# Broadcast normalising, a side chain on unnormalised rows, and new orders in a decoder-layer kernel

## The diff under test

It has these parts. The four scalings of the probabilities by the reciprocal sums become one operation with a broadcast operand. The first two norms are no longer applied: since LayerNorm does not see a scale, TensorE transposes the raw sums, the scale reaches the next norm as its eps (`carried`, `spread`), the means are taken out by centred feed-forward weights (`weight_means`, `centre_weights`), and the gate's exponentials get the scale. The rotary tables are stored once and read as broadcasts. Loads, the cross attention, the split of the second half of x, the side pieces and the work behind the last unit get another order.

```diff
             load_qk(1)
-            load_v(0)
             sp.dma_start(mask[:, :], score_mask).then_inc(mask_in, 16)
             sp.dma_start(ident_pad[:, :], identity).then_inc(mask_in, 16)
+            load_v(0)
             load_qk(2)
-            sp.dma_start(x_second, x_T[:, :, PAIR:2 * PAIR]).then_inc(xT2_in, 16)
...
+            def weight_means():
+
+                pe.wait_ge(zeroed, 4)
+                pe.wait_ge(own_added, 2)
+                for k in range(KT):
+                    mm = pe.matmul(bank_o[:, 0:FW], average[:, :], ffn_w[:, k, :], start=(k == 0), stop=(k == KT - 1))
+                mm.then_inc(mean_ready, 1)
             def x1_transposes(part):
-                pe.wait_ge(x1_done, end(part))
+                pe.wait_ge(x1_summed, end(part))
...
# TensorE, between(p)
-                if p in (5, 7, 9, 11):
-                    cross_energy((p - 5) // 2)
+                if p < BATCH:
+                    cross_energy(p)
+                if p == 17:
+                    weight_means()
...
# TensorE, behind the last unit
             attend(UNITS - 1)
+            pe.wait_ge(q_scaled, UNITS)
+            feed_forward(B1)
             out_project(UNITS - 2)
             out_project(UNITS - 1)
...
# VectorE, normalise(u)
-                for b in range(2):
-                    for c in range(2):
-                        part = probs[:, u % 2, b, c * S0:(c + 1) * S0]
-                        last = dve.tensor_scalar(part, part, rinv[:, 2 * b + c:2 * b + c + 1], None, ALU.mult)
-                last.then_inc(probs_done, 1)
+                blocks = probs[:, u % 2, :, :].rearrange("p b (c n) -> p (b c) n", c=2)
+                dve.tensor_tensor(blocks, blocks, rinv[:, :].unsqueeze(2).to_broadcast([P, 4, S0]),
+                                  ALU.mult).then_inc(probs_done, 1)
...
# VectorE, the loop over units
             for p in range(UNITS):
                 mask_and_max(p)
+                if p == 0:
+                    k_scale(1)
                 if p >= 2:
                     head_low(p - 2)
-                normalise(p)
                 between(p)
                 if p + 2 < UNITS:
                     q_scale(p + 2)
+                normalise(p)
+                if p + 2 < UNITS:
                     k_scale(p + 2)
 
             head_low(UNITS - 2)
-            ln3_sums(B1)
             head_low(UNITS - 1)
...
-            norm_apply(0, T4, acc[:, 4, :], x1_done)
...
# ScalarE, the loop over units: exps(p) comes ahead of the weights' high halves
                 first_in(p)
+                exps(p)
+                copy_values(p)
+                between(p)
+                if p >= 1:
+                    copy_probs(p - 1)
                 if p + 3 < UNITS:
                     weight_high(p + 3)
                 if p % 2 and (p - 1) // 2 < GROUPS:
                     o_high((p - 1) // 2)
                 if p % 2 == 0 and p // 2 + 1 < GROUPS:
                     v_high(p // 2 + 1)
-                exps(p)
-                copy_values(p)
-                if p == 2:
+                if p == 5:
                     act.wait_ge(xT2_in, 16)
                     act.activation(x_hi[:, :, PAIR:2 * PAIR], x_second, ACT.Copy).then_inc(x2hi_done, 1)
...
# ScalarE, behind the last unit
             head_high(UNITS - 2)
             copy_probs(UNITS - 1)
-            norm_apply(2, B1, in_rows, x3_done_act)
             head_high(UNITS - 1)
+            copy_fed(B1)
             for part in (T4, T5, T6, T7):
                 copy_x1T(part)
+            for part in (T4, T5, T6, T7):
+                copy_mixed(part)
...
# GpSimd
+                if norm == 0:
+                    pool.tensor_scalar(carried[:, 0, i:z], moments[:, 0, i:z, 1], EPS, EPS, ALU.add,
+                                       ALU.mult).then_inc(ln_carried, 1)
+                    return
```

More of the change, by code:

```diff
@@ L173, in build @@
         ln_moments = [sem(f"ln_moments{i}") for i in range(3)]
-        ln_stats, ln_veps = sem("ln_stats"), sem("ln_veps")
+        ln_stats, ln_carried, ln_spread = sem("ln_stats"), sem("ln_carried"), sem("ln_spread")
         ln_rstd = [sem(f"ln_rstd{i}") for i in range(3)]
[L176 to L179, removed]
+        ln_shift = sem("ln_shift")
+        x1T_ready, x1T_copied = sem("x1T_ready"), sem("x1T_copied")
+        xm_ready, x2_summed, x2T_ready, x2T_copied = (
+            sem(n) for n in ("xm_ready", "x2_summed", "x2T_ready", "x2T_copied"))
+        mean_ready, centred = sem("mean_ready"), sem("centred")
         own_added, ff_ready, ff_copied, lmax_done, lexp_done, gate_step, lora_done = (
@@ L258, in _ @@
                     load_o(p // 2)
+                if p == 6:
+                    sp.dma_start(ffn_w[:, :, :], ffn_T).then_inc(ffn_in, 16)
+                    sp.dma_start(lora_b[:, :], lora_bT).then_inc(ffn_in, 16)
+                    sp.dma_start(tri[:, :], below).then_inc(ffn_in, 16)
+                if p == 8:
+                    sp.wait_ge(xproj_ready, 4)
+                    sp.wait_ge(x2lo_done, 1)
+                    sp.dma_start(acc[:, :, :], x_nat).then_inc(nat_in, 16)
             for part, done, count in ((B0, x3_done_act, 2), (B1, x3_done_act, 4), (T4, x3_done_act, 5),
@@ L427, in cross_mix @@
                     for k in range(KT):
-                        mm = pe.matmul(bank_b[i][:, m * DM:(m + 1) * DM], x1_T(part)[:, k, m * P:(m + 1) * P],
+                        mm = pe.matmul(bank_mix.get(i, bank_b[i])[:, m * DM:(m + 1) * DM], x1_T(part)[:, k, m * P:(m + 1) * P],
                                        mix_T[:, i // 2, k, :], start=(k == 0), stop=(k == KT - 1))
@@ L493, in between @@
                 if p == 25:
-                    gates(B0)
+                    lora_transposes(B0)
                 if p == 26:
+                    feed_forward(B0)
+                if p == 27:
                     x2_transposes(B1)
-                if p == 27:
+                if p == 28:
                     gates(B1)
[L499 to L503, removed]
+                if p == 31:
                     lora_transposes(B1)
-                if p == 31:
-                    feed_forward(B1)
             def bank_o_free(p):
[L510 to L513, removed]
+                if p < BATCH:
+                    pe.wait_ge(energy_copied, p + 1)
+                if p in (6, 8, 10, 12):
+                    pe.wait_ge(mix_copied, (p - 6) // 2 + 1)
+                if p == 17:
+                    pe.wait_ge(centred, 1)
+                if p == 19:
+                    pe.wait_ge(x1T_copied, end(B0))
                 if p == 20:
-                    pe.wait_ge(x1T_copied, end(B0))
+                    pe.wait_ge(x2_summed, end(B0))
                 if p == 21:
-                    pe.wait_ge(x2_summed, end(B0))
+                    pe.wait_ge(x2T_copied, end(B0))
                 if p == 22:
+                    pe.wait_ge(ff_copied, end(B0))
+                if p == 23:
                     pe.wait_ge(x1T_copied, end(B1))
-                if p == 23:
-                    pe.wait_ge(x2T_copied, end(B0))
                 if p == 24:
@@ L524, in bank_o_free @@
                 if p == 25:
-                    pe.wait_ge(ff_copied, end(B0))
+                    pe.wait_ge(lT_copied, end(B0))
                 if p == 26:
+                    pe.wait_ge(x3_summed, end(B0))
+                if p == 27:
                     pe.wait_ge(x2T_copied, end(B1))
-                if p == 27:
+                if p == 28:
                     pe.wait_ge(ff_copied, end(B1))
[L530 to L534, removed]
+                if p == 31:
                     pe.wait_ge(lT_copied, end(B1))
-                if p == 31:
-                    pe.wait_ge(x3_summed, end(B1))
             first_projections()
-            cross_project(0)
-            cross_project(1)
+            for n in range(4):
+                cross_project(n)
             q_project(1)
             k_project(1)
-            cross_project(2)
-            cross_project(3)
             pe.wait_ge(mask_in, 32)
@@ L610, in rotate, with both, table @@
                 h = HD // 2
-                dve.tensor_tensor(rope[:, n, :], src[:, :], cosT[:, :], ALU.mult)
-                dve.tensor_tensor(rope[0:h, n + 1, :], src[h:HD, :], sinT[h:HD, :], ALU.mult)
-                return dve.tensor_tensor(rope[h:HD, n + 1, :], src[0:h, :], sinT[0:h, :], ALU.mult)
+                def both(rows):
+                    return rows.rearrange("p (b n) -> p b n", b=2)
+                def table(rows):
+                    return rows.unsqueeze(1).to_broadcast([rows.shape[0], 2, SEQ])
+                dve.tensor_tensor(both(rope[:, n, :]), both(src[:, :]), table(cosT[:, :]), ALU.mult)
+                dve.tensor_tensor(both(rope[0:h, n + 1, :]), both(src[h:HD, :]), table(sinT[h:HD, :]), ALU.mult)
+                return dve.tensor_tensor(both(rope[h:HD, n + 1, :]), both(src[0:h, :]), table(sinT[0:h, :]), ALU.mult)
             def q_scale(u):
```

(168 more changed lines are left out.)

156 lines of the change are left out of this document (61 added, 95 removed).

## What the kernel has to compute

```python
# attention, 16 heads of 128, window 64
q, k, v = heads(x @ w_qkv.T); q, k = _rope(q, k)
att = softmax(where(valid, q @ k.T / sqrt(128), -inf))
x = _layernorm(x + (att @ v) @ w_o.T)
# cross mixing of columns: attention over ctx (4, 256, 128)
query, key = ctx @ Wq.T + bq, ctx @ Wk.T + bk
attention = softmax(query @ key.T)                  # (4, 256, 256)
x = _layernorm(x + einsum('bln,bmn->blm', x, attention))
# feed forward: dense 256x256, 8 experts of rank 16, the best two
probs = softmax(x @ gate_w.T); cw = top-2 of probs, divided by their sum
t = (x @ A_w) * cw
x = _layernorm(x + x @ weight.T + 16 * (t @ B_w))
```

## The kernel as it stood

| | |
|---|---|
| median of 3 runs | 347.81 us (347.65 to 348.18) |
| profiled execution, its own time | 347.41 us |
| its span, first to last instruction | 345.5 us |
| busy in the span | PE 315.5 (91%), DVE 269.8 (78%), ACT 173.3 (50%), POOL 164.2 (48%) |
| PE busy in 0 to 20, 20 to 40, 40 to 60 us | 13.15, 15.98, 16.31 us; granted clock 1.00, 0.91, 0.91 |
| PE busy in 60 to 300 us | 236.95 of 240 us |
| PE busy in 300 to 320, 320 to 346 us | 16.27, 16.87 us; granted clock 1.00, 0.91 |

### Profiler output for the unedited kernel

The page is one execution under the profiler, slowest core; times in us unless marked ns, Lnnn a source line. Parts: engine busy times, 40 slices in busy tenths (PEclk is TensorE's granted clock), DMA queues, the critical chain, the costliest instruction groups (busy, mean ns, idle before and its releaser), DMA issues.

```text
span 345.5 us, 6424 instructions
## 1 busy us (share of the span) xinstructions
PE 315.5 (91%) x2112; PEld 276.4 (80%) x2112; DVE 269.8 (78%) x852; ACT 173.3 (50%) x545; POOL 164.2 (48%) x169
## 2 busy tenths in 40 slices
PE   2996859999999999989999999999999999887793
PEld 1575758989888888879999989999899999777571
DVE  3748888888888888888888887787688886632684
ACT  2363644555574655646444465565355554553141
POOL 1575665555554555545544456464254441401424
PEclk9999898999999999999999999999999999999899
DMA  6961211121222120011011101010111000000001
GB/s 234 308 207 66 62 35 63 61 64 61 64 62 63 61 64 30 22 41 35 31 42 42 37 26 33 8 32 30 32 31 33 1 2 1 2 30 31 2 0 62
DMA packets 9809, 18.22 MB, mean 53 GB/s; under 512 B 1200, under 2 KB 2224, under 8 KB 9648
## 3 DMA queue, kind: packets, MB, share of 16 engines
q1 hardware_dynamic: 9776, 17.81, 16.0%
HBM read 16.75 MB, written 1.05 MB: 52 GB/s over the span
## 4 chain that ended last, share of the span: by engine, by line
PE 52%; DVE 22%; issue 11%; ACT 9%; POOL 3%; DMA 2%; SPq 0%; POOLq 0%; DVEq 0%; ACTq 0%
PE bank_v L270 8%; PE bank_y L270 8%; PE bank_q L270 8%; PE bank_k L270 7%; ACT probs L889 6%; DVE rope L611 5%; DVE probs L640 5%; DVE rope L613 4%; PE bank_o L362 4%; PE bank_s L339 3%; PE bank_o L364 2%; PE bank_s L333 2%; DVE rope L612 2%; DMA rope<-x_T_dram 1%; PE bank_t L350 1%
## 5 line engine op out<-in xcount | busy, mean ns | idle before, releaser
L1095 POOL TENSOR_TENSOR qr<-rope 128x512 f32<-128x512 f32 x32 | 41.0, 1282 | 101.9 <-DVE rope L613 101.9
L889 ACT ACTIVATE probs<-masked,nmin 128x128 f32<-128x128 f32 x128 | 49.9, 391 | 44.5 <-issue 36.3
L879 ACT ACTIVATE head_hi<-bank_o 128x512 fp32r<-128x512 f32 x32 | 19.1, 597 | 73.5 <-PE bank_o L364 73.5
L1095 POOL TENSOR_TENSOR kr<-rope 128x512 f32<-128x512 f32 x32 | 41.5, 1296 | 26.1 <-DVE rope L613 26.1
L640 DVE TENSOR_SCALAR probs<-probs,rinv 128x128 f32<-128x128 f32 x128 | 46.3, 423 | 1.1
L1079 POOL TENSOR_TENSOR qk_lo<-stage,qk_hi 128x512 fp32r<-128x512 f32 x32 | 41.1, 1283 | 9.3 <-ACT qk_hi L853 9.3
L270 PE MATMUL bank_v<-v_hi,x_hi 128*128 128x256 f32 x128 | 39.4, 308 | 0.2 <-ACT vals L897 0.2
L270 PE MATMUL bank_y<-o_hi,head_hi 128*128 128x256 f32 x128 | 36.5, 285 | 2.2 <-DVE head_lo L645 2.2
L270 PE MATMUL bank_v<-v_hi,x_lo 128*128 128x256 f32 x128 | 36.3, 284 | 0.0
L270 PE MATMUL bank_y<-o_lo,head_hi 128*128 128x256 f32 x128 | 36.2, 283 | 0.0
L270 PE MATMUL bank_y<-o_hi,head_lo 128*128 128x256 f32 x128 | 36.2, 283 | 0.0
(11 more groups left out here) (178 smaller groups left out, 909.7 us busy)
## 6 DMA issues: line engine op xcount, KB each, us to landing
stage<-w_qk_dram SPq DMA_DIRECT2D x32, 256.0 KB, 2.9
stage<-w_v_dram SPq DMA_DIRECT2D x8, 256.0 KB, 3.0
stage<-w_o_dram SPq DMA_DIRECT2D x8, 256.0 KB, 3.0
acc<-x_nat_dram SPq DMA_DIRECT2D x1, 1024.0 KB, 8.0
rope<-x_T_dram SPq DMA_DIRECT2D x2, 256.0 KB, 4.2
acc<-ctx_T_dram SPq DMA_DIRECT2D x1, 512.0 KB, 6.0
energy<-x_T_dram SPq DMA_DIRECT2D x1, 512.0 KB, 6.3
out_dram<-acc SPq DMA_DIRECT2D x2, 256.0 KB, 2.5
```

What stands on the lines that cost most here:

```text
L879: act.activation(head_hi[:, u % 4, :], bank_o[:, :], ACT.Copy).then_inc(head_hi_done, 1)
L889: last = act.activation(probs[:, u % 2, b, o], masked[:, b, o], ACT.Exp, bias=nmin[:, b, c:c + 1], scale=-1.0, accum_out=rsum[:, 2 * b + c ...
L1095: pool.tensor_tensor(dst[:, u % 2, :], rope[:, n, :], rope[:, n + 1, :], ALU.add).then_inc(rotated, 1)
```

## Measured

Slower: a run takes 4.5% more time than it did.

The changed kernel takes 363.29 us (363.11 to 364.36), against 347.95 us for the kernel before in the same comparison: a ratio of 1.0448 (95% interval 1.0426 to 1.047), 15.3 us slower. Its profiled execution took 363.33 us, with a span of 361.3 us.

A forecast was written before the change was run, and what follows sets the result against it. TensorE was taken to bound 60 to 300 us, chains of dependent steps the start and end. 5 - 1.3 + 4 + 3.5 = 11 us less of 347.8, rounded down a little to 337.5 us, range 332 to 342.

The forecast's parts named there:

- TensorE is the limit of the middle: Between 60 and 300 us TensorE idles only 3 us of 240, so VectorE's saved 1.0 us a unit stays off the path.
- The other side: New order makes TensorE wait about 0.4 us in each of 32 units; with no start gain about 349 us; slower: chance 0.06.
- one operation over 128x512 takes about 0.69 us: Normalising on VectorE: four scalings at 423 ns make 1.7 us a unit; one operation should take about 0.69 us.
- the start gains 5 us: First 60 us, TensorE idle 14.6: shorter VectorE chain, earlier exponentials, later x split and cross energies filling holes save 5 us.
- The wait of 4.5 us: In the start, a TensorE wait taken as one for the first probabilities, from a VectorE chain that the change shortens.
- the weight means cost about 1.3 us: In the middle, two added matmuls for the weight means cost about 1.3 us; 256-wide fp32 ones take 0.43 us each.
- the end gains 4 and 3.5 us: From head_lo to output projection about 4 us less; from there to the last statistics about 3.5 of 18 us less.

## Afterwards

### Why the prediction was wrong

The forecast was 337.5 us, about 10 us less than before and with a chance of 0.92 for faster; the kernel took 363.29 us and is 15.3 us slower.

**The main cause.** In VectorE's queue the change puts normalising of unit p between the q and the k scaling of unit p+2. That makes it part of a ring of dependences: q projection on TensorE, q scaling, normalising, k scaling, masking and head_lo (the low half of the attention's output) on VectorE, then transposes and the next q projection on TensorE. The ring takes 9.72 us in a plain unit of the changed kernel, while TensorE's own matmuls of such a unit take 8.39 us. With normalising alone put back ahead of the side piece and the q scaling the changed kernel takes 331.53 us: that one place costs 31.8 us, and all else in the change together gains 16.4 us on 347.95. The broadcast multiplication, alone in the kernel before, gains 10.0 us; how the rest divides between the unnormalised side chain and the other orders is not shown. Moving normalising alone in the kernel before makes that one 380.29 us. Both directions agree, so this is shown and not only argued. That the q and k scalings were pulled apart is not the cause: with normalising behind both, the kernel took 372.94 us. Ahead of the q scaling it fills a time in which VectorE waits for the q projection anyway, and costs nothing on the path.

**Two parts of this cost.** One is the length of the ring itself. In a plain unit without side work TensorE alone takes 8.39 us; with normalising in the new place and nothing in its way the unit takes 8.73 to 8.76 us. The other is a collision. When the q scaling ends, GpSimd starts its add of q, and normalising, 0.17 us later, gets almost nowhere until GpSimd is done; the unit then takes 9.71 to 9.73 us. With GpSimd told to add q only behind normalising the kernel took 351.32 us, so this meeting costs 12.0 us. The other 19.8 us are not the place alone: in that run normalising still met the low halves of the v and output weights on GpSimd in most of units 4 to 15, and added up to 30.4 us instead of the 24.0 us of its old place. By an estimate from these numbers, with each us of collision counted as one of the kernel, some 18 of the 31.8 us are collisions and some 13 the place, with TensorE's side pieces in series with the ring. Both come with the place: in the old one normalising has a median of 692 ns.

**Step: TensorE is the limit of the middle, idle for only 3 us of 240, so what changes on VectorE stays off the path there.** This is the step that failed. The sum has 1.3 us for the middle, for the weight means alone, and nothing for the new place of normalising; the middle took 22.3 us more, 267.0 after 244.7. An engine that is 99% busy bounds the kernel in the order that was profiled; it says nothing of a new order. VectorE's own busy time fell from 269.8 to 262.6 us and still the chain that ended last went from 22% to 46% VectorE. I should have laid the ring out: 6.8 us of VectorE operations from the arrival of q to head_lo with the 0.69 us that I assumed and the reciprocal, and 2.1 us of transposes and q projection, is an estimate of 8.9 us, over the 8.39 us of the plain units of before (without the collision they took 8.74 us), and the side pieces and the collision come on top. Also in the other direction the step failed: with only the broadcast multiplication in the kernel before, the middle fell by 4.0 us, although TensorE looked busy.

**The other side: TensorE waits about 0.4 us in each of 32 units, and the start gains nothing, 349 us.** The sum doesn't come out: 0.4 us in 32 units is 12.8 us, and with 1.3 us for the weight means and the 7.5 us of the end it is about 354 us. The mechanism was named, normalising behind the q scaling, but priced without a row: it costs 1.06 us a unit (267.0 against 238.4 us over 27 units, between the changed kernel and the one with normalising back). Its chance of 0.06 was far too small for the one item that stands in every unit. The measured 363.29 us is beyond either figure.

**Step: one operation over 128x512 takes about 0.69 us, four scalings 1.7 us.** The size of the one alone was right: 691 ns at the least, and 692 ns as the median with normalising in its old place. In the new place its mean was 1311 ns. The 423 ns for each of the four was a mean over two kinds of unit: the four took 0.87 us in units 17 to 31 and about 2.0 us in most units before, where they met GpSimd. So the collision stood in the trace of before, and the saving was not 1.0 us in every unit. The row that I took it from, head_lo, reads one operand from PSUM; normalising reads both from SBUF, as GpSimd's operations do. The page "SBUF — State Buffer" of the Trainium skill, section on the two separate sides of SBUF, says that VectorE, in an operation with two SBUF inputs, and GpSimd hold a shared port pair by an exclusive lock and that the loser blocks fully. The trace agrees: an operation that began 0.17 us behind GpSimd's 1.26 us add took 1.65 us and ended 0.56 us behind it. Only beside three of GpSimd's small power operations does it show no such wait.

**Step: the start gains 5 us.** It gained 1.7 us with normalising in its new place, and 3.9 us with it put back. With the broadcast multiplication alone in the kernel before it gained 5.1 us. So one operation alone can give the forecast gain, and the other orders, which also move the cross energies' work on TensorE into this stretch, show no gain beside it. A part is clock, which no run holds apart: the granted clock between 20 and 40 us was 0.91 in both kernels with the old orders and 1.00 in both with the new ones, and between 40 and 60 us it was 0.91 in the kernel before and in the changed one, and 1.00 in the other two. The other orders of the start were not run by themselves. The wait of 4.5 us that the forecast took for one for the first probabilities is a wait for head_lo.

**Step: the weight means cost about 1.3 us.** The four matmul passes took 1.58 us in the trace; the size of the term holds, though two matmuls at 0.43 us are 0.86 and not 1.3 us.

**Step: the end gains 4 and 3.5 us.** From the start of unit 31 to the end it gained 4.9 us, not 7.5. All runs of the changed order have this same end, 39.2 us, but the one with normalising behind both scalings (39.5). The 4 us were read from VectorE's chain from one head_lo to the output projection, 5.9 us. But TensorE had work in most of that stretch: its only wait there, for head_lo, was 2.2 us. Feed forward, which was moved into the gap, ends right where the output projection begins (336.44 us), and the output projection came 14.4 us behind the start of unit 31 instead of 16.4, a gain of 2.1 us. From there to the end it is 24.8 after 27.6 us, a gain of 2.8 us; that it comes from the two norms taken off the path was not tried by itself.

### What to carry to other kernels

Before you move an operation in one engine's queue, write down the ring through the engines that has to close once in each iteration, add up its members in the new order, and compare the sum with the iteration of the busiest engine; busy shares don't show this. An operation belongs where its engine waits anyway, and not behind the arrival that the next iteration hangs on. Where an operation of VectorE that reads only SBUF will start just behind one of GpSimd, count its time from the end of GpSimd's, as here, and look for such pairs in every stage. Here one long operation was better than four short ones that GpSimd could get in between (0.69 against 2.00 us).

### What the hardware showed that I had not expected

- The collision works both ways, by who begins first: normalising that began 0.17 us late took 1.65 us instead of 0.69, and GpSimd's low v half that began 0.04 us behind normalising took 1.80 us instead of 1.29.
- The end of the later one follows the end of the earlier one: wherever normalising of the changed kernel began inside a weight half or an add of GpSimd of 1.26 to 1.28 us, 0.16 to 0.76 us into it, it ended 0.54 to 0.55 us behind GpSimd's end. Beside GpSimd's small power operations (0.71 to 0.72 us, three times) it took its 0.69 us all the same.
- The short scalings with a per-partition scalar also suffer: four of 128x128 took 0.87 us alone and 2.00 us beside a GpSimd operation that began 0.03 us behind the first. The same page and section of the Trainium skill name VectorE's 2-port modes as holders of the pair; that these scalings ran in such a mode no trace here shows.
- The rotary multiplications, with one operand in PSUM, don't collide: that of k at 183.42 us in the kernel before took 0.69 us beside GpSimd's add of q, which began at 183.47 and took its usual 1.28 us. In the changed kernel 101 rotary multiplications began while a long GpSimd operation ran, and none took over 0.70 us.
- With only the four scalings made one in the kernel before, whose TensorE was busy 99% of the middle, the middle still got 4.0 us shorter. Busy TensorE time in units 4 to 16 was 107.8 us before and 106.1 us after, for the same matmuls and at a granted clock of 1.00 in both; where the busy time hid the difference no run shows.

The four scalings alone, and a rotary multiplication beside GpSimd's add, in the kernel before:

```profile
179.66 0.87 DVE L640 TENSOR_SCALAR probs<-probs,rinv 128x128 f32<-128x128 f32 x4
...
183.42 0.69 DVE L611 TENSOR_TENSOR rope<-bank_k,cosT 128x512 f32<-128x512 f32 x1
...
183.47 1.28 POOL L1095 TENSOR_TENSOR qr<-rope 128x512 f32<-128x512 f32 x1 [3.73 <-DVE rope L613]
```
